# The first of eight copies that pick the selected heads' queries moves to ScalarE, and all engines' steps get a new order

## What was changed

ScalarE gets a step `d_pick`: when the first half of the queries is there, it copies head 0 into both ranks of `QS`, without a predicate. VectorE's `d_pick` for the first half waits for it and starts with head 1, so 7 predicated copies stay for each tile. A row that selected head 0 keeps the plain copy; every other one is overwritten. The tables of TensorE, VectorE, ScalarE and GpSimd are in a new order; the rest is unchanged. Cut to its core:

```diff
+        first_pick = signal("first_pick", "ACT", "d_pick")
...
+            def d_pick(t):
+                act.wait_ge(*qd_mm.at(t, 1))
+                nc.scalar.activation(QS[t], PS[t][:, 0, 0:HD].rearrange("p (a h) -> p a h", a=1).broadcast_to((P, RANKS, HD)),
+                                     ACT.Copy).then_inc(first_pick.sem, 1)
...
                 dve.wait_ge(*oh_ready.at(t, 1))
                 if half:
                     dve.wait_ge(*picked.at(t, 1))
-                for h in range(EH):
+                else:
+                    dve.wait_ge(*first_pick.at(t, 1))
+                for h in range(1 - half, EH):
```

Of the orders, the stretches that the text speaks of:

```diff
 VectorE, before the head attention's result of tile 0
-down:3/1 c_stats/1 c_scores:3/0 c_norm/1 c_probs:2/0 spline_upper:2 spline_lower:2 spline_lower:3 kan_sum/0
+spline_lower:2 spline_lower:3 down:3/1 c_stats/1 c_scores:3/0 c_norm/1 c_probs:2/0 kan_sum/0
 VectorE, splines of tile 0
-kan_within:0/0 kan_silu/0 c_scores:3/1 spline_upper:3 c_probs:2/1 kan_spline:0/0 kan_within:1/0 kan_lower:0/0
+kan_within:0/0 spline_upper:2 kan_silu/0 c_scores:3/1 c_probs:2/1 kan_spline:0/0 kan_within:1/0 spline_upper:3 kan_lower:0/0
 VectorE, picks
-kan_within:0/1 kan_within:1/1 d_values_gate/0 d_best/0 kan_spline:0/1 kan_lower:0/1 kan_spline:1/1
-kan_lower:1/1 d_one_hot/0 d_pick:0/0 d_pick:1/0 src_stats/1 moa_norm/1 d_turn/1 d_rel/0 d_values_gate/1
-d_best/1 d_gates/0 d_one_hot/1 d_pick:0/1 d_pick:1/1 d_scores:0/0
+kan_within:0/1 kan_within:1/1 kan_spline:0/1 kan_lower:0/1
+kan_spline:1/1 kan_lower:1/1 d_values_gate/0 d_best/0 d_one_hot/0 d_pick:0/0 d_pick:1/0 src_stats/1
+moa_norm/1 d_turn/1 src_norm/1 d_rel/0 d_gates/0 d_values_gate/1 d_best/1 d_one_hot/1 d_pick:0/1 d_pick:1/1 d_scores:0/0
 ScalarE, head attention
-c_scores:1/0 halve_base c_scores:2/0 up:3/1 c_probs:1/0 c_scores:3/0 c_turn/1 c_probs:3/0 c_query/1 c_result/0
+c_scores:1/0 up:3/1 c_scores:2/0 c_probs:1/0 c_scores:3/0 c_turn/1 c_probs:3/0 c_query/1 halve_base c_result/0
 TensorE, fill work
-c_scores:0/1 c_scores:1/1 c_probs:0/1 kan_turn/0 ... kan_turn/1 kan_idle:0/0 kan_idle:0/1 kan_idle:1/0 d_turn/0
+c_scores:0/1 c_scores:1/1 kan_idle:0/0 c_probs:0/1 kan_turn/0 ... kan_idle:0/1 kan_turn/1 kan_idle:1/0 d_turn/0
-d_one_hot/0 d_picked/0 kan_idle:1/1 d_turn/1
+d_one_hot/0 kan_idle:1/1 d_picked/0 d_turn/1
 VectorE, last experts
-f_columns/0 ff_stats/1 ff_norm/1 f_bias/0 f_down:0/0 f_turn/1 f_gate/1 f_best/1 f_spread/1 f_down:1/0 f_columns/1
+f_columns/0 d_out/1 ff_stats/1 ff_norm/1 f_bias/0 f_turn/1 f_gate/1 f_best/1 f_spread/1 f_base/1 f_columns/1 f_down:0/0 f_down:1/0
```

More of the change, by code:

```diff
@@ L96 @@
     "PE": """
[L97 to L111, removed]
@@ L112 @@
-        f_up:1/1 f_columns/1 f_down:2/0 f_down:3/0 f_bias/1 f_up:2/1 f_down:0/1 f_down:1/1 f_down:4/0 f_down:2/1
-        f_down:3/1 f_down:5/0 f_down:4/1 f_up:3/1 f_down:5/1 f_down:6/0 f_down:6/1 f_down:7/1 f_down:7/0 f_down:8/0
-        f_down:8/1
+        first_idle keys_a fold_a a_turn/0 a_scores/0 a_turn/1 values_a a_probs/0 a_scores/1 a_values/0 values_c
+        a_probs/1 keys_c b_turn/0 a_values/1 b_gate/0 up:0/0 up:1/0 b_columns/0 down:0/0 b_bias/0 up:2/0 down:1/0
+        up:3/0 down:2/0 b_turn/1 down:3/0 b_gate/1 up:0/1 up:1/1 c_turn/0 up:2/1 c_query/0 b_columns/1 down:0/1
@@ new lines @@
+        c_scores:0/0 b_bias/1 c_scores:1/0 up:3/1 c_probs:0/0 down:1/1 down:2/1 c_scores:2/0 down:3/1 c_probs:1/0
+        c_residual/0 c_scores:3/0 c_probs:2/0 c_values:0/0 c_values:1/0 c_turn/1 c_probs:3/0 c_query/1 c_values:2/0
+        c_values:3/0 c_result/0 c_scores:0/1 c_scores:1/1 kan_idle:0/0 c_probs:0/1 kan_turn/0 c_scores:2/1
+        c_residual/1 c_probs:1/1 c_scores:3/1 c_values:0/1 c_values:1/1 c_probs:2/1 kan_base/0 c_probs:3/1
+        c_values:2/1 c_values:3/1 kan_mm:0/0 kan_mm_lower:0/0 c_result/1 kan_mm:1/0 kan_mm_lower:1/0 kan_idle:0/1
@@ new lines @@
+        kan_turn/1 kan_idle:1/0 d_turn/0 kan_base/1 d_query:0/0 d_query:1/0 d_keys/0 d_values_gate/0 kan_mm:0/1
+        kan_mm_lower:0/1 kan_mm:1/1 kan_mm_lower:1/1 d_one_hot/0 kan_idle:1/1 d_picked/0 d_turn/1 d_rel:0/0 d_rel:1/0
+        d_values_gate/1 d_query:0/1 d_query:1/1 d_keys/1 scores_idle:0/0 d_one_hot/1 d_scores/0 d_columns/0
+        d_picked/1 d_probs:0/0 d_rel:0/1 d_probs:1/0 d_values:0/0 d_rel:1/1 d_values:1/0 heads_idle:0/0 d_scores/1
+        d_heads:0/0 scores_idle:0/1 d_heads:1/0 d_sum:0/0 d_sum:1/0 d_columns/1 d_probs:0/1 d_probs:1/1
@@ L115 @@
+        heads_idle:0/1 f_turn/0 d_values:0/1 d_values:1/1 f_gate/0 f_up:0/0 d_heads:0/1 f_up:1/0 d_heads:1/1
+        d_sum:0/1 d_sum:1/1 f_columns/0 f_down:0/0 f_bias/0 f_up:2/0 f_turn/1 f_down:1/0 f_gate/1 f_up:0/1 f_up:1/1
+        f_columns/1 f_up:2/1 f_bias/1 f_down:0/1 f_down:1/1 f_down:2/0 f_up:3/1 f_down:2/1 f_down:3/1 f_down:3/0
+        f_down:4/1 f_down:5/1 f_down:4/0 f_up:3/0 f_down:5/0 f_down:6/1 f_down:6/0 f_down:7/0 f_down:7/1 f_down:8/1
+        f_down:8/0
     """,
     "DVE": """
-        a_stats/0 keys_a a_norm/0 a_stats/1 fold_a a_norm/1 a_mask/1 a_mask/0 a_scores/0 iota a_scores/1 a_factor/0
@@ L118 @@
[L118 to L122, removed]
@@ L123 @@
-        spline_lower:3 kan_sum/0 c_scores:0/1 kan_stats/0 c_scores:1/1 kan_norm/0 c_probs:0/1 kan_turn/0 c_scores:2/1
-        kan_within:0/0 kan_silu/0 c_scores:3/1 spline_upper:3 c_probs:2/1 kan_spline:0/0 kan_within:1/0 kan_lower:0/0
-        kan_spline:1/0 kan_lower:1/0 kan_sum/1 kan_stats/1 kan_norm/1 src_stats/0 kan_turn/1 moa_norm/0 kan_silu/1
-        d_turn/0 kan_within:0/1 kan_within:1/1 d_values_gate/0 d_best/0 kan_spline:0/1 kan_lower:0/1 kan_spline:1/1
-        kan_lower:1/1 d_one_hot/0 d_pick:0/0 d_pick:1/0 src_stats/1 moa_norm/1 d_turn/1 d_rel/0 d_values_gate/1
@@ L128 @@
[L128 to L132, removed]
@@ L133 @@
-        f_down:2/1 f_down:3/1 f_down:4/1 f_down:5/0 f_down:5/1 f_down:6/0 f_down:6/1 f_down:7/0 f_down:7/1 f_down:8/1
-        f_down:8/0
+        keys_a a_stats/0 a_norm/0 a_stats/1 fold_a a_norm/1 a_mask/1 a_mask/0 a_scores/0 a_scores/1 a_factor/0
+        a_values/0 b_stats/0 values_c a_factor/1 b_norm/0 iota b_gate/0 b_best/0 b_depth/0 b_spread/0 b_columns/0
+        a_values/1 b_stats/1 b_norm/1 down:0/0 b_bias/0 down:1/0 down:2/0 down:3/0 c_stats/0 c_norm/0 b_gate/1
+        b_depth/1 b_best/1 b_spread/1 spline_less:0 b_columns/1 spline_less:1 spline_upper:0 spline_less:2
@@ new lines @@
+        spline_upper:1 c_scores:0/0 spline_lower:0 c_scores:1/0 down:0/1 b_bias/1 down:1/1 c_probs:0/0 spline_lower:1
+        spline_less:3 down:2/1 c_scores:2/0 spline_lower:2 spline_lower:3 down:3/1 c_stats/1 c_scores:3/0 c_norm/1
+        c_probs:2/0 kan_sum/0 c_scores:0/1 kan_stats/0 c_scores:1/1 kan_norm/0 c_probs:0/1 kan_turn/0 c_scores:2/1
+        kan_within:0/0 spline_upper:2 kan_silu/0 c_scores:3/1 c_probs:2/1 kan_spline:0/0 kan_within:1/0
+        spline_upper:3 kan_lower:0/0 kan_spline:1/0 kan_lower:1/0 kan_sum/1 kan_stats/1 kan_norm/1 src_stats/0
@@ new lines @@
+        kan_turn/1 moa_norm/0 kan_silu/1 d_turn/0 kan_within:0/1 kan_within:1/1 kan_spline:0/1 kan_lower:0/1
+        kan_spline:1/1 kan_lower:1/1 d_values_gate/0 d_best/0 d_one_hot/0 d_pick:0/0 d_pick:1/0 src_stats/1
+        moa_norm/1 d_turn/1 src_norm/1 d_rel/0 d_gates/0 d_values_gate/1 d_best/1 d_one_hot/1 d_pick:0/1 d_pick:1/1
+        d_scores:0/0 d_scores:1/0 d_probs/0 d_factors/0 d_gates/1 d_rel/1 d_spread:0/0 d_spread:1/0 d_heads/0
+        d_scores:0/1 d_scores:1/1 src_norm/0 d_out/0 ff_stats/0 d_factors/1 d_probs/1 ff_norm/0 f_turn/0 d_spread:0/1
@@ L135 @@
+        f_base/0 f_gate/0 f_best/0 d_spread:1/1 d_heads/1 f_spread/0 f_columns/0 d_out/1 ff_stats/1 ff_norm/1
+        f_bias/0 f_turn/1 f_gate/1 f_best/1 f_spread/1 f_base/1 f_columns/1 f_down:0/0 f_down:1/0 f_bias/1 f_down:0/1
+        f_down:1/1 f_down:2/0 f_down:2/1 f_down:3/1 f_down:4/1 f_down:3/0 f_down:5/1 f_down:4/0 f_down:5/0 f_down:6/1
+        f_down:6/0 f_down:7/1 f_down:7/0 f_down:8/1 f_down:8/0
     """,
     "ACT": """
-        keys_a fold_a a_turn/0 a_scores/0 gate_tanh a_turn/1 values_a a_probs/0 a_scores/1 a_probs/1 b_turn/0 up:0/0
@@ L138 @@
-        b_spread/0 b_turn/1 up:1/0 keys_c up:2/0 query_bias up:3/0 b_spread/1 up:0/1 c_turn/0 up:1/1 c_query/0 up:2/1
-        c_scores:0/0 c_scores:1/0 halve_base c_scores:2/0 up:3/1 c_probs:1/0 c_scores:3/0 c_turn/1 c_probs:3/0
-        c_query/1 c_result/0 c_scores:0/1 c_scores:1/1 kan_turn/0 kan_distance:0/0 kan_silu/0 c_probs:1/1
+        keys_a fold_a a_turn/0 a_turn/1 gate_tanh a_scores/0 values_a a_probs/0 a_scores/1 a_probs/1 b_turn/0
+        b_spread/0 up:0/0 keys_c up:1/0 up:2/0 up:3/0 b_turn/1 query_bias up:0/1 up:1/1 b_spread/1 c_turn/0 c_query/0
@@ L141 @@
+        up:2/1 c_scores:0/0 c_scores:1/0 up:3/1 c_scores:2/0 c_probs:1/0 c_scores:3/0 c_turn/1 c_probs:3/0 c_query/1
+        halve_base c_result/0 c_scores:0/1 c_scores:1/1 kan_turn/0 kan_distance:0/0 kan_silu/0 c_probs:1/1
         c_scores:2/1 kan_squares:0/0 c_scores:3/1 kan_distance:1/0 c_probs:3/1 kan_squares:1/0 c_result/1 kan_turn/1
```

(14 more changed lines are left out.)

## The program it belongs to

```python
def _moa(x, gate_w, q_w, q_b, k_w, k_b, v_w, v_b, o_w, o_b, rel_table):
    gates = _topk_gates(x @ gate_w, KA)                      # KA = 2 of EA = 8
    q = (jnp.einsum('bsd,edh->bseh', x, q_w) + q_b) * HD ** (-0.5)
    k = x @ k_w + k_b
    v = x @ v_w + v_b
    scores = jnp.einsum('bqeh,bkh->beqk', q, k)
    rel_s = jnp.einsum('bqeh,rh->beqr', q, rel_table)
    ...
    p = jax.nn.softmax(scores, axis=-1)
    ctx = jnp.einsum('beqk,bkh->bqeh', p, v)
    out = jnp.einsum('bqeh,ehd,bqe->bqd', ctx, o_w, gates)
    return out + jnp.einsum('bqe,ed->bqd', gates, o_b)
```

## Baseline

| | before |
|---|---|
| median of 3 runs | 162.98 us (162.9 to 163.06) |
| profiled execution, its time | 163.49 us |
| its span on the slowest core | 161.8 us |
| TensorE busy | 151.8 us (94%) |
| VectorE busy | 103.5 us (64%) |
| ScalarE busy | 64.3 us (40%) |
| GpSimd busy | 11.7 us (7%) |
| predicated copies, 16 | 7.1 us, 443 ns each |

### Profiler output for the unedited kernel

One profiled execution on the slowest core, in us unless ns is written; L12 is line 12 of the kernel. 1 busy time (PEld: TensorE's weight loads), 2 busy tenths in 40 slices (PEclk: granted clock), 3 DMA queues, 4 the chain that ended last, 5 costly groups with the idle time before them and its releaser, 6 DMA issues.

```text
span 161.8 us, 2646 instructions; the slowest of 8 cores (159.6 to 161.8 us)
## 1 busy us (share of the span) xinstructions
PE 151.8 (94%) x890; PEld 124.8 (77%) x890; DVE 103.5 (64%) x324; ACT 64.3 (40%) x205; POOL 11.7 (7%) x24
## 2 busy tenths in 40 slices
PE   6899999999999988789999998999999999999991
PEld 6668899979978856347876686668788989998880
DVE  0142666315848676898968986787456575648874
ACT  3014203980645543797039002238146250472020
POOL 8210100001000010100030001000010001000000
PEclk9999999999999999999999999999999999999999
DMA  4999999999470399400000000110300000000001
GB/s 112 267 284 292 203 308 362 339 368 316 182 250 9 71 301 245 165 0 0 6 0 0 0 0 0 65 41 17 95 0 0 6 0 0 0 0 4 0 0 65
DMA packets 6276, 17.69 MB, mean 109 GB/s; under 512 B 724, under 2 KB 2936, under 8 KB 5880
## 3 DMA queue, kind: packets, MB, share of 16 engines
q1 hardware_dynamic: 5544, 16.74, 33.9%
q10 hardware_dynamic: 720, 0.79, 1.6%
HBM read 16.74 MB, written 0.79 MB: 108 GB/s over the span
## 4 chain that ended last, share of the span: by engine, by line
PE 84%; ACT 5%; DVE 4%; DMA 2%; issue 2%; DVEq 1%; POOL 0%; ACTq 0%
PE psum L519 78%; DMA ctx_columns<-in_ctx_t 2%; PE psum L544 2%; PE psum L679 1%; ACT room_late_tile L1051 1%; ACT room_probs_tile L969 1%; PE psum L797 1%; DVE probs_columns_tile L1279 1%; ACT room_late_tile L1002 1%; DVE room_late_tile L1413 1%; ACT probs_columns_tile L977 1%; DVEq L190 0%; PE psum L696 0%; PE psum L778 0%; ACT room_late_tile L1010 0%
## 5 line engine op out<-in xcount | busy, mean ns | idle before, releaser
L519 PE MATMUL psum<-normed_columns_tile,w_slot 128*128 128x128 f32 x256 | 30.9, 276 | 0.0
L519 PEld LDWEIGHTS psum<-normed_columns_tile,w_slot 128*128 128x128 f32 x256 | 30.1, 192 | 0.9 <-issue 0.5
L519 PE MATMUL psum<-w_slot,hidden_columns_tile 128*128 128x256 f32 x128 | 29.7, 381 | 0.3 <-issue 0.2
L519 PEld LDWEIGHTS psum<-w_slot,hidden_columns_tile 128*128 128x128 f32 x128 | 23.5, 190 | 4.5 <-issue 1.7
L947 ACT ACTIVATE hidden_columns_tile<-psum,packed_weights 128x128 f32<-128x128 f32 x64 | 17.9, 378 | 13.2 <-PE psum L519 13.2
L1442 DVE SCALAR_TENSOR_TENSOR residual_rows_tile<-psum,gates_tile,residual_rows_tile 128x256 f32<-128x256 f32 x30 | 13.8, 481 | 2.4 <-PE psum L519 1.8
L498 POOL TENSOR_TENSOR rstd_tile<-rstd_tile,minus_half 128x1 f32<-128x1 f32 (+1 forms) x12 | 6.9, 576 | 109.6 <-DVE rstd_tile L1106 109.6
L519 PE MATMUL psum<-spline_weights,room_late_tile 128*128 128x256 f32 x64 | 14.4, 381 | 0.0
L519 PEld LDWEIGHTS psum<-spline_weights,room_late_tile 128*128 128x128 f32 x64 | 12.0, 190 | 2.2 <-issue 0.6
L519 PE MATMUL psum<-packed_weights,normed_columns_tile 128*128 128x512 f32 (+3 forms) x40 | 10.8, 398 | 0.1
L969 ACT ACTIVATE room_probs_tile<-psum,neg_max_tile 128x256 f32<-128x256 f32 x16 | 7.4, 470 | 5.8 <-DVE neg_max_tile L1272 5.8
(11 more groups left out here) (178 smaller groups left out, 224.8 us busy)
## 6 DMA issues: line engine op xcount, KB each, us to landing
w_slot<-in_units SPq DMA_DIRECT2D x16, 512.0 KB, 10.1
packed_weights<-in_packed SPq DMA_DIRECT2D x1, 2711.5 KB, 25.4
spline_weights<-in_spline_w SPq DMA_DIRECT2D x2, 1024.0 KB, 22.9
first_weights<-in_opening SPq DMA_DIRECT2D x6, 128.0 KB, 4.7
packed_weights<-in_packed SPq DMA_DIRECT2D x1, 512.0 KB, 8.6
rel_rows<-room_late_tile SPq DMA_DIRECT2D x2, 256.0 KB, 2.2
bias_rows<-in_rows SPq DMA_DIRECT2D x1, 328.5 KB, 7.4
ctx_columns<-in_ctx_t ACTq DMA_DIRECT2D x2, 128.0 KB, 4.0
```

What stands on the lines that cost most here:

```text
L519: return pe.matmul(o, a, b, start=start, stop=stop)
```

## Forecast, written ahead of the run

The prediction took TensorE to bound the kernel over most of its span, with time to win only where it waits or fills. 162.98 - 0.49 - 0.1 + 0.2 - 0.1 = 162.5 us, range 161.5 to 163.5 us.

## On the chip

Slower: a run takes 1.5% more time than it did.

The changed kernel took 165.64 us (165.21 to 165.96, 4 runs) beside 162.97 us of the kernel before: a ratio of 1.0146, with a 95% interval of 1.0114 to 1.0177 (the quotient of the two medians is 1.0164). By the medians it is 2.7 us slower, where 0.5 us less was forecast. The profiled execution took 165.96 us, and its slowest core has a span of 164.2 us, beside 163.49 and 161.8 us of before.

The account below looks back on a forecast made before the run.

Parts of the forecast that it names:

- TensorE bounds the kernel, and its work is unchanged: Over most of the span TensorE is busy; time can only be won where it waits or only fills.
- Tile 1's picks: Mixture of heads, tile 1: one of eight predicated copies less gains 0.49 us; ScalarE's plain copy costs nothing.
- 0.1 us for the order around them: Gate weights leave the gap between tile 1's ranking and picks, a normalisation precedes the load's copy: 0.1 us gained together.
- Tile 0's picks: Mixture of heads, tile 0: TensorE works on the splines until the picks are nearly over, so nothing is counted.
- The weight scaling in front of the attention's result: Head attention: base-weight scaling, about 0.62 us, now precedes tile 0's result copy; partly hidden by fill work, 0.2 us lost.
- The sheared load: Issued at 104.30, it lands a little before 108, so the bias addition may gain less than the picks.
- 0.1 us from fewer stalls between steps: A further gain of 0.1 us from fewer stalls between steps, named beside the last stage.
- The last stage: TensorE and VectorE are both near full in the last 12 us; moving accumulations later neither wins nor loses.

## Afterwards

### Why the prediction was wrong

The main cause of the measured outcome is a step that the prediction did not look at: the new order of GpSimd, whose table went from `clear_keys zero_padding a_power/0 a_power/1` to `zero_padding a_power/0 a_power/1 clear_keys`. The kernel before clears the attention's head keys at 1.44 us, while VectorE still waits for its first input; the changed kernel clears them directly behind tile 1's factor, for 1.80 us, just when VectorE starts the normalisation of tile 1. The normalisation then takes 1.86 us instead of 0.41, and TensorE waits 1.26 us for it. The wait alone costs about 1.0 us: the clearing moved in the kernel before cost 1.0 us (164.20 against 163.18 us), with hardly a lowered clock, and the changed kernel took 164.38 against 163.38 us in its one execution without one. The rest goes with TensorE's clock. On five cores of two profiled executions it fell to 1.2 GHz behind that wait, which costs such a core another 1.5 us (on the slowest, the values product takes 3.40 us instead of 1.89), and the slowest of eight cores is the time; by their mean clock 13 of 66 cores had it. With the clearing alone put back, the ratio went from 1.0146 to 1.0021 (0.9991 to 1.0051); with it alone moved in the kernel before, to 1.0063 (1.0030 to 1.0096); with half of it moved, the normalisation took 1.01 us. That the wait brings the clock down is less firmly shown: with the wait filled by unread products no core of 22 had a lowered clock.

The Trainium skill, "SBUF — State Buffer", section "Who interferes with whom", says that VectorE and GpSimd share one pair of ports, that a `tensor_scalar` in its 2-port mode and a GpSimd instruction exclude one another for the whole instruction, and that whoever comes second blocks. The measured 0.41, 1.01 and 1.86 us beside clearings of none, 0.95 and 1.80 us agree with it: the clearing started 0.08 or 0.09 us earlier. No run shows the ports themselves, or the mode in which the instruction ran.

Point by point:

- *TensorE bounds the kernel, and its work is unchanged.* Right as far as it goes: 151.7 against 151.8 us busy. As a ground for the sum it failed, since the opening, where TensorE has no other work at hand, was taken as unchanged. This is the step that failed. The sum held terms for the picks, the head attention and the last stage, and none for the first 20 us, although the change moves a long GpSimd instruction there.
- *Tile 1's picks, 0.49 us of gain, and 0.1 us for the order around them.* The copies do take 0.48 us less (3.40 against 3.88), but VectorE first waits 0.45 us there for ScalarE's copy of head 0. That copy was taken to cost nothing, as ScalarE is nearly idle; but ScalarE waits for the queries itself, and its 0.39 us stand between them and VectorE's copies. From the second turning of that stage to the end of the picks it is 7.43 us, 7.60 before: 0.17 us came of it.
- *Tile 0's picks, nothing.* Wrong. In the new order the ranking and the picks stand behind all spline steps, and VectorE's addition for tile 1 right behind the picks holds up TensorE. With all eight copies predicated in the new order the stretch between the two turnings of the mixture of heads was 16.17 us, with seven 15.68: 0.49 us, the size that was forecast, at the other tile. Against the kernel before, whose stretch is 15.46 us, it does not pay for its order.
- *The weight scaling in front of the attention's result, 0.2 us lost.* About right: TensorE's wait for that copy went from 0.56 to 0.92 us, and the stretch that holds it from 7.47 to 7.75 us.
- *The sheared load, which may swallow some of the gain.* It was looked at for tile 0's scores only. In the kernel before it came late for tile 1's: on three of eight cores TensorE waited 0.8 to 1.0 us behind it, and in the changed kernel on none. No run separates which step of the new order did that.
- *0.1 us from fewer stalls between steps.* No run shows this term.
- *The last stage, neither way.* Right: from its first turning to TensorE's end 36.7 us before and 36.8 after.

Behind the opening, gains and losses thus cancel in the median of the cores: 138.35 us against 138.2. Against the cores of before on which the sheared load was not late, 137.5 us, it is 0.8 us lost. The plain copy is worth about 0.6 us in the new order by the traces (138.98 us from the first experts' turning to TensorE's end without it, 138.35 with it), and the rest of the new order costs 0.8 us by the medians. Which of its many steps do so was read from the stages only and not tested one by one.

### What to carry to other kernels

When a change gives all engines a new order, the small engines' orders are to be costed too: look for the one long instruction of GpSimd, and at what VectorE runs from SBUF to SBUF at that time. A clearing or constant that is needed late belongs where both engines are idle, not behind the small step for which VectorE waits, since there VectorE starts in the same moment as it. And a wait of TensorE can cost more than its length. Here the clock fell behind it on some cores, and the slowest core is the time.

### What the runs showed of the hardware

- A VectorE `tensor_scalar` of 128x256 in float32, from SBUF to SBUF, was held by a GpSimd memset until that had ended, plus 0.14 or 0.15 us: 0.41 us alone, 1.01 us beside 0.95 us, 1.86 us beside 1.80 us, on every core of every profiled execution where they met. The profile books the hold as busy time of VectorE and not as idle time, so no list of waits names GpSimd.
- The clock fell after idle times of TensorE that were short by themselves: 0.35, 0.47 and 1.26 us within some 4 us on the slowest core. By the mean clock of a core (0.986 to 0.990) this befell 13 of 66 cores with the same program, 1 of 64 with idle times of 0.47 and 1.07 us, and 0 of 22 with the long wait filled; the kernel before shows such a core too, but on 2 of 208, and the changed kernel with the clearing early on 1 of 80. Where the fall is in a trace, on five cores, the clock stayed at 1.2 GHz for about 3 us. The Trainium skill, "TensorE: Matmul & The Clock Gate", Part 1, says that the clock depends on how busy TensorE has been recently; the traces agree in the main, with 2.06 us busy of 4.00 ahead of the fall and 3.35 us with the wait filled, where it held; but of two cores with 2.20 us busy of the same 4.00 one lost the upper level and one kept it.
